# Rescheduling a linear-attention, gated feed-forward and routed-expert kernel so that each group's second half lies in the next group's scans

## The diff under test

The order of all three engines is unrolled over four periods: in period p the scans of group p+1 run together with the norm, residual, up/gate, down and choice of group p; only the placing follows in the next period. Up/gate is computed feature-major, so that its result feeds the down projection without transposes. The product of the router and the down weights is computed once on the chip and stands in eight extra columns of the down weights. Wo is scaled by gamma and centred once; the factor of the norm is applied after it, with beta and x added from rows loaded from DRAM. Up/gate weights are loaded for each row's expert instead of all at once.

```diff
@@ sync: loads
-            sp.dma_start(wug[:, :], w_upgate).then_inc(S["s_ugd"], 16)
-            sp.dma_start(wd[:, :], w_down).then_inc(S["s_ugd"], 16)
-            sp.dma_start(w2[:, :], w_2).then_inc(S["s_w2"], 16)
+            sp.wait_ge(S["expert_ready"], 1)
+            load_upgate(0)
             spread_v(2, 0)
+            load_upgate(1)
+            spread_v(3, 1)
+            load_upgate(2)
+            load_upgate(3)
@@ scalar
+            act.activation(wo_g[:, :], wr[:, 5 * P:6 * P], ACT.Copy, scale=cols[:, 1:2]).then_inc(S["wo_scaled"], 1)
             take_h(0)
...
+            act.dma_start(wdd[:, :], w_down_d).then_inc(S["s_wdd"], 16)
             gate(0)
...
+            act.dma_start(wd[:, :, 0:P], w_down.rearrange("p (k d) -> p k d", d=P)).then_inc(S["s_ugd"], 16)
+            act.dma_start(xr[:, :, :].rearrange("p b d -> p (b d)"), x_rows).then_inc(S["s_xr"], 16)
...
+            act.dma_start(w2[:, :], w_2).then_inc(S["s_w2"], 16)
+            for g in range(NG):
+                if g + 1 < NG:
+                    gate(g + 1)
+                take_y(g)
+                if g:
+                    row_weights(g - 1)
+                if g + 2 < NG:
+                    take_h(g + 2)
+                    take_xc(g + 2)
+                root(g)
...
+                take_x1T(g)
+                silu(g, 0)
+                silu(g, 1)
+                take_c(g, 0)
+                silu(g, 2)
+                take_c(g, 1)
+                silu(g, 3)
+                take_c(g, 2)
+                take_c(g, 3)
+                row_values(g)
@@ vector
+            def residual(g):
+                dve.wait_ge(S["act_sd"], g + 1)
+                link(dve.reciprocal(rstd[:, :], sd[:, :]))
+                dve.wait_ge(S["pe_o"], g + 1)
+                dve.wait_ge(S["xr_ready"], g + 1)
                 for i in range(GB):
+                    b = g * GB + i
+                    last = dve.scalar_tensor_tensor(x1[:, b, :],
+                                                    B_Y[:, i * P:(i + 1) * P], rstd[:, i:i + 1],
+                                                    xr[:, b, :], ALU.mult, ALU.add)
+                last.then_inc(S["x1_ready"], 1)
...
+            for p in range(NG - 1):
+                g = p + 1
+                if p:
+                    place(p - 1)
+                cut_states(g)
+                scan(g, 0)
+                scan(g, 1)
+                times_q(g, 0)
+                norm_stats(p)
+                scan(g, 2)
+                times_q(g, 1)
+                residual(p)
+                scan(g, 3)
+                times_q(g, 2)
+                times_q(g, 3)
+                hidden(p, 0)
+                scan(g, 4)
+                hidden(p, 1)
+                times_q(g, 4)
+                scan(g, 5)
+                hidden(p, 2)
+                times_q(g, 5)
+                hidden(p, 3)
+                scan(g, 6)
+                best_two(p)
+                scan(g, 7)
+                places_of_best(p)
+                times_q(g, 6)
+                choose(p)
+                times_q(g, 7)
@@ tensor
             def gate_q(g, which):
                 if which == 0:
-                    pe.wait_ge(S["prod_ready"], g * E)
+                    pe.wait_ge(S["scanned"], g * E)
...
+            def up_gate(g, n):
+                bank, r = row_bank(g, n), n
...
+                pe.wait_ge(s_ug[half * GB + n], g // 2 * 16 + 16)
+                for c in range(4):
+                    pe.matmul(bank[:, c * P:(c + 1) * P], wug[:, half * GB + n, c * P:(c + 1) * P],
+                              x1T[:, n * P:(n + 1) * P], start=(c == 0), stop=False, skip_group_check=True)
+                for c in range(4):
+                    ins = pe.matmul(bank[:, c * P:(c + 1) * P], brow[:, bass.ds(e * (2 * H2) + BUG + c * P, P)],
+                                    ones[:, :], start=False, stop=(c == 3), skip_group_check=True)
...
+            def down(g, n, e):
...
+                    pe.matmul(bank[:, 0:CW], hid[:, r, c * P:(c + 1) * P],
+                              wd[:, bass.ds(e * 2 + c, 1), :].rearrange("p k c -> p (k c)"),
+                              start=(c == 0), stop=False, skip_group_check=True)
...
+            def router_of_down():
+                pe.wait_ge(S["s_wdd"], 16)
+                for k in range(2 * E):
+                    last = pe.matmul(B_W[:, k * E:(k + 1) * E], wdd[:, k * P:(k + 1) * P], wrt[:, :],
+                                     start=(k == 0), stop=(k == 2 * E - 1), skip_group_check=True)
+                last.then_inc(S["pe_wdr"], 1)
...
+            for p in range(NG):
+                g, n = p + 1, p + 2
+                if g < NG:
+                    gate_q(g, 0)
+                if n < NG:
+                    project_h(n)
+                reduce_y(p, 1, False)
+                if g < NG:
+                    gate_q(g, 1)
+                if p:
+                    ranks_of(p - 1)
+                y_T(p)
+                if n < NG:
+                    project_c(n)
+                mix_heads(p)
+                if n < NG:
+                    project_vk(n, 0)
+                    project_vk(n, 1)
+                x1_T(p)
...
+                reg[0] = up_gate(p, 0)
+                reg[1] = up_gate(p, 1)
+                if p == NG - 1:
+                    reg[2] = up_gate(p, 2)
+                    down(p, 0, reg[0])
+                    reg[3] = up_gate(p, 3)
+                    down(p, 1, reg[1])
+                else:
+                    down(p, 0, reg[0])
+                    reg[2] = up_gate(p, 2)
+                    down(p, 1, reg[1])
+                    reg[3] = up_gate(p, 3)
+                    reduce_y(g, 0, False)
+                down(p, 2, reg[2])
+                down(p, 3, reg[3])
+            ranks_of(NG - 1)
```

More of the change, by code:

```diff
@@ L30 @@
 ROW = P + 2
+CW = P + E
 REGION = NT + P
@@ L41 @@
 C_COLS = C_ROUTER + E
-C_B1 = C_COLS + 3
-C_BIAS = C_B1 + E * FC
+C_B1 = C_COLS + 4
+C_BDOWN = C_B1 + E * FC
+C_BIAS = C_BDOWN + E
 SMALL = C_BIAS + NBIAS // P
@@ L65, in adaln_attn_ffn_kernel @@
         x_sb = sb("x_sb", [P, NT])
+        xr = sb("xr", [P, NB, P])
+        wo_g = sb("wo_g", [P, P])
+        wo_c = sb("wo_c", [P, P])
+        o_beta = sb("o_beta", [P, P])
         wf = sb("wf", [P, 2 * P])
@@ L189, in adaln_attn_ffn_kernel @@
         s_scatter = [sem(f"s_scatter{b}") for b in range(2)]
+        s_ug = [sem(f"s_ug{n}") for n in range(2 * GB)]
         s_w1j = [sem(f"s_w1j{r}") for r in range(RING)]
@@ L196, in grp, with row_bank @@
             return bass.ds(g * GT, GT)
[L198 to L204, removed]
+        def row_bank(g, n):
+            return (B_ROW + [B_A, B_Q])[n] if g == NG - 1 else B_ROW[n % 2]
         def rows_sent_before(eng, g):
[L208 to L211, removed]
+            if g >= 2:
+                eng.wait_ge(s_scatter[g % 2], g // 2 * (16 * GB * TOPK))
         def pad_experts(eng, half):
@@ L279, in _ @@
             sp.wait_ge(S["s_padrow"], 16 * (E + 1))
-            sp.wait_ge(s_scatter[0], 2 * (16 * GB * TOPK))
-            sp.wait_ge(s_scatter[1], (NG - 2) * (16 * GB * TOPK))
+            for b in range(2):
+                sp.wait_ge(s_scatter[b], NG // 2 * (16 * GB * TOPK))
             for r in range(RING):
@@ L313, in key_value, with add_beta, scatter @@
             def key_value(g):
-                half = g % 2 if isinstance(g, int) else pool.snap(g % 2)
                 pool.wait_ge(S["act_k"], g + 1)
-                first = isinstance(g, int) and g == 0
-                for e in range(SPREAD if first else 0, E):
+                for e in range(SPREAD if g == 0 else 0, E):
                     pool.wait_ge(s_vload[e], g * 16 if e < SPREAD else g * 16 + 16)
-                    st = state[:, bass.ds(half, 1), e, :].rearrange("p g t -> p (g t)")
-                    pool.tensor_tensor(st, st, k_sb[:, grp(g)], ALU.mult).then_inc(S["kv_ready"], 1)
-            def scatter(groups, b):
+                    pool.tensor_tensor(state[:, g % 2, e, :], state[:, g % 2, e, :], k_sb[:, grp(g)],
+                                       ALU.mult).then_inc(S["kv_ready"], 1)
+            def add_beta(g):
+                rows_g = xr[:, g * GB:(g + 1) * GB, :]
+                pool.tensor_tensor(rows_g, rows_g, o_beta[:, :].unsqueeze(1).broadcast_to([P, GB, P]),
+                                   ALU.add).then_inc(S["xr_ready"], 1)
+            def scatter(g):
                 pool.wait_ge(S["brow_zero"], 1)
-                pool.wait_ge(S["slot_ready"], groups)
-                pool.wait_ge(S["rows_ready"], groups)
+                pool.wait_ge(S["slot_ready"], g + 1)
+                pool.wait_ge(S["rows_ready"], g + 1)
                 for i in range(GB):
@@ L333, in scatter @@
                         pool.indirect_dma_start(
-                            out=routed, out_offset=bass.IndirectOffsetOnAxis(ap=slot[:, b, i, k:k + 1], axis=0),
-                            in_=rows[:, b, i, k, :], in_offset=None,
```

(234 more changed lines are left out.)

287 lines of the change are left out of this document (99 added, 188 removed).

## The computation

```
xc = x @ W_base.T + b_base + 2 * sum_e cond[e] * (x @ A_e.T) @ B_e.T
q, k, v = xc @ Wq.T, xc @ Wk.T, xc @ Wv.T;  a = sigmoid(xc @ Wg.T)     # 16 heads of 8
h_t = a_t[:, None] * h_{t-1} + k_t[:, None] * v_t[None, :];  y_t = q_t @ h_t
x1 = x + (layernorm(y) * gamma + beta) @ Wo.T
e = argmax(cond)                                       # one expert for a row
c = (silu(x1 @ W_up[e].T + b_up[e]) * (x1 @ W_gate[e].T + b_gate[e])) @ W_down[e].T + b_down[e]
logits = c @ router_w.T;  top 2 of 8, softmax of the two
out = x1 + sum over the two of weight * (gelu(c @ w1.T + b1) @ w2.T + b2)
```

## Baseline

| | before |
|---|---|
| median of three runs | 261.55 us |
| profiled execution | 257.35 us, span 255.5 us |
| PE busy / weight loads | 179.9 us / 126.9 us |
| DVE busy, of it the 32 scans | 133.6 us, 38.8 us (1215 ns each) |
| ACT busy / POOL busy | 112.2 us / 110.0 us |
| DMA | 37.06 MB, mean 145 GB/s |
| granted clock of PE, 95 to 115 / 115 to 130 / 130 to 146 us | 0.79 / 1.00 / 0.74 |
| PE busy in 130 to 146 us | 5.49 us |

### One profiled run, no edit

One profiled execution on the slowest core, in us unless ns is written; L12 is line 12 of the kernel. 1 busy time (PEld: TensorE's weight loads), 2 busy tenths in 40 slices (PEclk: granted clock), 3 DMA queues, 4 the chain that ended last, 5 costly groups with the idle time before them and its releaser, 6 DMA issues.

```text
span 255.5 us, 5288 instructions
## 1 busy us (share of the span) xinstructions
PE 179.9 (70%) x1111; PEld 126.9 (50%) x1117; DVE 133.6 (52%) x469; ACT 112.2 (44%) x292; POOL 110.0 (43%) x111
## 2 busy tenths in 40 slices
PE   0897193689679948895783002998999999999500
PEld 0341021333244425443462002997999999999400
DVE  0349929566989896964335501233433444344125
ACT  2244031266458742737666000554555655655100
POOL 5106593006900897204717770143445544455600
PEclk9999759599999985899997555899999999999955
DMA  5416599619203801000101371466676766764078
GB/s 147 184 60 205 185 313 416 271 63 254 56 0 91 268 17 51 30 3 21 52 21 55 115 195 43 136 190 201 151 208 167 209 192 176 217 172 144 29 238 255
DMA packets 24778, 37.06 MB, mean 145 GB/s; under 512 B 3859, under 2 KB 12824, under 8 KB 24377
## 3 DMA queue, kind: packets, MB, share of 16 engines
q1 hardware_dynamic: 18112, 26.20, 33.1%
q10 hardware_dynamic: 4316, 6.38, 8.9%
q0 software_dynamic: 2336, 4.31, 5.1%
HBM read 29.91 MB, written 7.42 MB: 146 GB/s over the span
## 4 chain that ended last, share of the span: by engine, by line
PE 52%; DVE 21%; DMA 10%; issue 8%; ACT 4%; POOL 3%; ACTq 1%; SPq 1%; POOLq 0%; DVEq 0%
PE bank L1088 13%; PE bank L1097 12%; DVE state L606 7%; DVE prod L611 5%; PE bank L892 4%; DMA w1j<-w 3%; POOL routed L333 3%; PE bank L909 2%; PE bank L959 2%; PE bank L881 2%; DMA state<-mixed 2%; DMA x_sb<-xT 2%; PE bank L1077 2%; DVE z_sb L652 2%; PE bank L858 2%
## 5 line engine op out<-in xcount | busy, mean ns | idle before, releaser
L539 ACT ACTIVATE state<-bank,small_sb 128x128 f32<-128x128 f32 x156 | 44.5, 368 | 53.6 <-PE bank L1088 50.9
L354 POOL DMA_INDIRECT mixed<-state,jidx x39 | 38.1, 976 | 51.3 <-DVE state L819 49.3
L322 POOL TENSOR_TENSOR state<-state,k_sb 128x512 f32<-128x512 f32 x29 | 35.8, 1269 | 43.6 <-DMA state<-v_rows 43.6
L1088 PE MATMUL bank<-state,w1j 128*128 128x128 f32 x312 | 43.0, 283 | 1.1 <-DMA w1j<-w 1.1
L333 POOL DMA_INDIRECT routed<-rows,slot x32 | 31.4, 981 | 27.7 <-ACT rows L443 19.0
L1097 PE MATMUL bank<-w,state 128*128 x312 | 41.8, 277 | 0.1
L1088 PEld LDWEIGHTS bank<-state,w1j 128*128 128x128 f32 x312 | 39.6, 199 | 1.6 <-DMA w1j<-w 1.5
L606 DVE TENSOR_TENSOR_SCAN state<-bank,state 128x512 f32<-128x512 f32 x32 | 38.8, 1215 | 2.1 <-PE bank L872 1.8
L1097 PEld LDWEIGHTS bank<-w,state 128*128 128x128 f32 x312 | 37.9, 192 | 0.9 <-issue 0.5
L818 DVE COPY jidx<-state 128x1 uint32 (+1 forms) x39 | 6.0, 154 | 46.5 <-PE bank L1099 44.0
L1077 PE MATMUL bank<-small_sb,state 128*128 128x128 f32 x39 | 11.5, 295 | 19.4 <-DMA state<-routed 19.4
(11 more groups left out here) (132 smaller groups left out, 252.5 us busy)
## 6 DMA issues: line engine op xcount, KB each, us to landing
state<-v_rows SPq DMA_DIRECT2D x29, 256.0 KB, 5.2
w1j<-w SPq DMA_DIRECT2D x21, 256.0 KB
w1j<-w ACTq DMA_DIRECT2D x18, 256.0 KB
state<-routed SPq DMA_DIRECT2D x39, 65.0 KB, 2.2
wug<-w_upgate SPq DMA_DIRECT2D x1, 2048.0 KB, 11.0
w<-w SPq DMA_DIRECT2D x1, 2048.0 KB, 17.5
v_rows<-v_sb SPq DMA_DIRECT2D x4, 256.0 KB, 2.0
wd<-w_down SPq DMA_DIRECT2D x1, 1024.0 KB, 12.9
```

Source lines behind the costliest of these rows:

```text
L322: pool.tensor_tensor(st, st, k_sb[:, grp(g)], ALU.mult).then_inc(S["kv_ready"], 1)
L354: pool.indirect_dma_start(out=mixed, out_offset=bass.IndirectOffsetOnAxis(ap=jidx[:, r:r + 1], axis=0), in_=res[:, r, :], in_offset=None, ...
L539: last = act.activation(actT[:, r, c * P:(c + 1) * P], J_H[r][:, c * P:(c + 1) * P], ACT.Gelu, bias=b1[:, bass.ds(e * FC + c, 1)])
L1088: last = pe.matmul(J_H[r][:, c * P:(c + 1) * P], w1j[:, r, c * P:(c + 1) * P], jT[:, r, :], start=(c == 0), stop=(c == FC - 1), skip_group ...
```

## A guess before measuring

The prediction took VectorE and the chain closing each group, above all the last group's tail, to bound the scanned part. Tail gain 5.5 and scan gain 2 took 261.5 us to 254, range 246 to 262.

## On the chip

Slower: a run takes 8.7% more time than it did.

The changed kernel takes 278.1 us, the median of four runs (275.80 to 279.34). Its ratio to the kernel before is 1.0865, with a 95% interval of 1.076 to 1.097: it is slower by about 8.7%. With one more run the kernel before has a median of 259.19 us (four runs, 255.45 to 263.11) in place of the 261.55 above. Some executions of a kernel are disturbed and run over 1.5% longer: the ratio, here and with every experiment, leaves them out, the medians and ranges don't, and of the profiles shown only that of the run with the busy TensorE (275.28 us) is of a disturbed one.

What follows compares the result with a forecast made beforehand.

Steps and rivals of the forecast that it cites:

- The sum: Whole kernel: 261.5 us less 7.5, from the tail's 5.5 and the scans' 2, is 254 us.
- The scans gain 2 us.: Scan periods: VectorE's own work hardly changes, most of 2.89 us gate idle is hidden, new stalls count against; gain 2 us.
- the way to the other side: Early loads, fold and hidden-row waits lose 8 us on scans: 264.5, worse collision 268; within 2% 0.31, slower 0.12.
- The wait for the ranks: VectorE's wait in the next period for ranking matmuls behind last reduction and query projection: 1.10 us may become 2.5, twice.
- hidden rows: Between scans: all four rows' hidden products now lie there and can stall the scans; no separate size given.
- The gate asked for earlier: Before the second group: gate requested after the scans, not after the products, should hide most of 2.89 us VectorE idle.
- The new tail is about 16 us, a gain of 5.5.: Last reduction to last ranking, 21.6 us before: steps removed, preceding group's last rows end inside scans; about 16 us.
- The expert jobs are untouched.: Expert matmuls on the job list, after the scanned part: claimed untouched by the change, no gain or loss counted.

## Review

### Why the prediction was wrong

The forecast was 254 us, and the kernel takes 278.1. The main cause is that the new order makes VectorE wait inside the scans, where nothing covers it: in the three scan periods its busy time stays near 60 us, while they lengthen from 78.3 to 103.5 us. Three causes were each undone alone. With the bulk loads (wd, xr and w2: down weights, rows of x, expert weights) put back behind the loads of v into the scan state the kernel took 269.7 us, with the ranking matmuls moved ahead 271.1, with TensorE kept busy in the last two stages 272.2. Their gains overlap: the first two and an earlier read of the expert number together gave 265.2 us, 3.3% above the kernel before.

The sum started from 261.5 us, while the execution whose rows it used took 257.35; from there the same gains give about 250.

**"The scans gain 2 us."** This step failed: they lose 25.2. I counted VectorE's work, which hardly changed, as forecast, and not what each instruction in its fixed order must wait for.

- The bulk loads were named as the way to the other side, and that mechanism was right. The sum left it out. ScalarE issues wd and xr at 25.2 to 26 us and w2 at 30.7, and the second group's eight k products (GpSimd's products of the spread v, which these loads bring, with k) end at 52.3 us. With the three streams behind those loads they end at 40.2, and VectorE's waits of 1.49, 4.40 and 5.55 us vanish. The 5.55 is an order of GpSimd's: adding beta stands behind all eight products. The Trainium skill, "DMA: Bandwidth & Descriptors", section "Issuing engines are not separate DMA queues", says that transfers run on the same 16 DMA engines and interleave, whichever engine started them. The trace agrees: state loads on one queue were delayed by streams on another.
- The wait for the ranks was forecast at 2.5 us, twice; it measured 4.67, 4.01 and 2.31. The ranking matmuls stood behind the next group's h projection, the last reduction and the q projection, partly at half clock: the reduction's eight matmuls took 1.07 us ahead of the first of these waits and 1.94 ahead of the third. With the ranking moved ahead of all three, the wait disappears, and the time from one group's top-two search to the next falls by 5.5 and 4.7 us in the second and third periods. The mechanism was right, and the forecast was about half of the first two waits.
- That hidden rows (VectorE's products for the hidden layer, one per row) stall the scans was mentioned and not priced. Two shared banks for four rows cost 2.3 us in the third period, the only one where four banks were tried, with another order of the products; the wait for the first row (3.1 us) stayed.
- The gate asked for earlier worked as forecast: its wait went from 2.89 to 0.42 us.

**"The new tail is about 16 us, a gain of 5.5."** The tail is what follows the last group's scans; 3.1 us of the gain came from rows of steps that fall away, the rest was estimated. This term was too large: the gain is 2.3 us, and the reason is the speed of the steps that stay. From the last reduction to the ranking the tail takes 19.3 us instead of 21.6. TensorE's granted clock there is 0.65, where the kernel before had 1.00. The clock was down before the tail began: after a wait of 4.06 us for VectorE, the last reduction's eight matmuls took 1.94 us, where the group before had 1.07. In the chain behind it the eight up/gate matmuls of the four rows took 2.07, 2.02, 1.27 and 1.14 us in turn, so the full clock came back only in the third row. With useless bf16 matmuls ahead of that reduction and in the gaps behind it the clock stayed at 1.00, the first row's took 1.15 us and the stretch 15.8 us, close to the forecast. I had taken durations from a stretch at full clock. The Trainium skill, "TensorE: Matmul & The Clock Gate", section "Part 1: The HAM clock gate", says that the clock gate follows how busy TensorE has been; the run with the added matmuls agrees.

**"The expert jobs are untouched."** They took 112.6 us in the profile instead of 116.0. No run follows this.

What stays open: about 3% remains with the loads, the ranks and the number read mended. In that run's profile the last reduction ends 11.8 us later than before, and VectorE is busy 8.2 us more by then; most of this is small operations that take longer beside GpSimd (last section). That is read from rows; no run removes it. Half clock is another part: the tail of that run still takes 19.6 us at 0.64. Filling TensorE's gaps on top gave 263.6 us, no difference that can be told, since added matmuls were then in front of the last reduction. A better placing wasn't tried, and no run moved the up/gate loads of each row or the loads for folding the router.

### What to carry to other kernels

Work that is moved into another stage's idle time needs its inputs at that place in every in-order queue: follow each wait to the queue and the transfer that must end it, bulk loads on other queues included. Before a chain's steps are priced, look at what TensorE does ahead of it and between its steps: here it waited 4.06 us and went into the chain at half clock, and the steps took up to twice as long. Price them at the half-clock durations too, as the other bound. A small result that another engine waits for belongs ahead of large matmuls that nobody needs yet.

### What the hardware showed that I had not expected

With the three bulk loads put back behind the state loads, GpSimd's k products ran from 30.36 to 40.22 us, at the same time as VectorE's few operations that split the folded bias. VectorE's timeline, of the changed kernel and of that run:

```profile
34.13 0.24 DVE L678 TENSOR_SCALAR lb_sum<-lb_part,small_sb 128x64 bf16<-128x64 bf16 x1
34.40 0.20 DVE L680 CAST lb_part<-lb_rest 128x64 bf16<-128x64 f32 x1
34.63 0.28 DVE L681 SCALAR_TENSOR_TENSOR lb_sum<-lb_part,small_sb,lb_sum 128x64 bf16<-128x64 bf16 x1
```

```profile
35.31 1.26 DVE L678 TENSOR_SCALAR lb_sum<-lb_part,small_sb 128x64 bf16<-128x64 bf16 x1
36.60 1.20 DVE L680 CAST lb_part<-lb_rest 128x64 bf16<-128x64 f32 x1
37.84 1.23 DVE L681 SCALAR_TENSOR_TENSOR lb_sum<-lb_part,small_sb,lb_sum 128x64 bf16<-128x64 bf16 x1
```

In the changed kernel GpSimd was waiting at that moment. Each of these operations of 0.20 to 0.28 us takes about 1.2 us beside GpSimd, close to one of GpSimd's products (1.27 us), and the scan behind them starts at 40.40 us. The six operations on SBUF alone (L676 to L682, three of them shown) take 7.4 us instead of 1.4; in the choosing of the first group L633, L638 and L641 take 2.9 instead of 0.6. This is what ate part of the gain when the loads were put back: until the last reduction VectorE is busy 88.9 us in that run, 80.9 in the changed kernel. The two operations in front of the six, which read a bank, keep their 0.2 us, and the scans, which read one operand from a bank, their 1.2 us beside GpSimd. The Trainium skill, "GPSIMD Engine Reference", section "1. Specifications", says that GpSimd shares its SBUF interfaces with VectorE and that contention arises with VectorE instructions in a two-port mode or with two SBUF inputs; the rows with two SBUF inputs (such as L681) agree and give the price. In which mode L678 and L680, with one, ran, no run here shows.
